# 3x3 convolutions of layer 1: two output columns from four products of combined columns and taps

## What was changed

The three taps of a row act on neighbouring columns. For output columns 2w and 2w+1 let a, b, c, d be the four input columns that they read, and k0, k1, k2 the taps of one row. The changed kernel forms four combined columns a-c, b+c, c-b, b-d and four combined taps k0, k0+k1+k2, k0-k1+k2, k2, multiplies them pairwise (summing over rows and input channels in PSUM as before) to m0..m3, and gets the two outputs as m0 + (m1+m2)/2 and (m1-m2)/2 - m3. It is used for `conv1` and `conv2`; the offsets keep their old form.

- POOL combines the taps once per image and convolution (`mix_weights`, 3 operations of 768 elements) and the columns of each block (`mix_columns`: 4 operations of 10 rows x 32 columns for each of the input channel halves, so 8 per block of `conv1` and 4 per block of `conv2`), in two buffers. The columns of blocks 0 and 1 are made during the sampling before.
- PE does 4 products x 3 rows (x 2 channel halves in `conv1`) of 256 columns into two PSUM banks; `p_four` gives two such pairs of banks in turn.
- ACT copies m1 out of PSUM (`second_half`), DVE forms the outputs in SBUF (`join`, 4 operations of 256 elements), and ACT's Silu then reads SBUF.
- DVE joins the first tile in the middle of `norm` (`meanwhile`).

```diff
+            def mix_weights(image, rows, outer_sum, even, part):
+                n = image * 6 + 3 * part
+                tt = nc.gpsimd.tensor_tensor
+                tt(outer_sum[:], rows[:, :, 0, :], rows[:, :, 2, :], add).then_inc(mixed_w, 1)
+                pool.wait_ge(mixed_w, n + 1)
+                tt(even[:], outer_sum[:], rows[:, :, 1, :], add).then_inc(mixed_w, 1)
+                tt(rows[:, :, 1, :], outer_sum[:], rows[:, :, 1, :], sub).then_inc(mixed_w, 1)
+                pool.wait_ge(mixed_w, n + 3)
+            def mix_columns(src, dst, rb, done):
+                pairs = src.rearrange("p h (w t) -> p h w t", t=2)[:, rows10(rb), :, :]
+                a, b = pairs[:, :, 0:W // 2, 0], pairs[:, :, 0:W // 2, 1]
+                c, d = pairs[:, :, 1:W // 2 + 1, 0], pairs[:, :, 1:W // 2 + 1, 1]
+                for j, (x, y, op) in enumerate(((a, c, sub), (b, c, add), (c, b, sub), (b, d, sub))):
+                    nc.gpsimd.tensor_tensor(dst[:, j, :, :], x, y, op).then_inc(done, 1)
+            def layer1(image):                     # POOL
+                pool.wait_ge(x1_ok, image * XPARTS + XPARTS)
+                pool.wait_ge(w1_in, image * 32 + 32)
+                mix_weights(image, rows1, outer1, even1, 0)
+                pool.wait_ge(bn1, image * BNS + 10)
+                for rb in range(2):
+                    columns1(rb, rb)
+                with pool.Fori(1, BLOCKS // 2) as r:
+                    for k in range(2):
+                        pool.wait_ge(conv_mm, image * BLOCKS + r * 2 + (k - 1))
+                        columns1(r * 2 + k, k)
+                pool.wait_ge(w2_in, image * 16 + 16)
+                mix_weights(image, rows2, outer2, even2, 1)
+                pool.wait_ge(s_ok, image * (4 * BLOCKS) + 12)
+                for rb in range(2):
+                    mix_columns(hz, turn2[rb], rb, mixed_x2)
+                with pool.Fori(1, BLOCKS // 2) as r:
+                    for k in range(2):
+                        pool.wait_ge(a2_mm, image * (2 * BLOCKS) + r * 4 + (2 * k - 2))
+                        mix_columns(hz, turn2[k], r * 2 + k, mixed_x2)
...
-            def conv1(n, rb, k):                   # PE
-                pe.wait_ge(conv_ev, n + 1)
-                for c in range(CC):
-                    for tap in range(9):
-                        i = mm(p_dec[:, k, :], c1_conv[:, c, tap, :],
-                               img[:, c, rows(rb, tap // 3), tap % 3:tap % 3 + W],
-                               start=c == 0 and tap == 0, stop=c == CC - 1 and tap == 8)
+            def conv1(image, rb, k):
+                n = image * BLOCKS + rb
+                pe.wait_ge(mixed_x1, n * (4 * CC) + 4 * CC)
+                pe.wait_ge(joined, tile1(image, rb) * 2 + 2)
+                for j in range(4):
+                    for c in range(CC):
+                        for y in range(3):
+                            taps = even1[:, 3 * c + y, :] if j == 1 else rows1[:, 3 * c + y, (0, None, 1, 2)[j], :]
+                            i = mm(four(k, j), taps, turn1[k][:, c, j, y:y + RB, :],
+                                   start=c == 0 and y == 0, stop=c == CC - 1 and y == 2)
+                    if j == 1:
+                        i.then_inc(second, 1)
                 i.then_inc(conv_mm, 1)
...
+            def conv2(image, rb, k, m):            # in the same way: 4 products x 3 rows of 256 columns
...
+            def conv1(image, rb, k):               # ACT
+                second_half(tile1(image, rb), k, half1)
+                act.wait_ge(joined, tile1(image, rb) * 2 + 6)
+                act.wait_ge(fuse_mm, image * BLOCKS + rb + 1)
+                fn(at1[:, k, :], pre1[:, k, :], ACT.Silu, bias=v1[:, 0:1]).then_inc(conv_ev, 1)
+            def second_half(tile, k, half):
+                act.wait_ge(second, tile + 1)
+                act.wait_ge(halves, tile * 2 + 2)
+                fn(half[:, 2, :], four(k, 1), ACT.Identity).then_inc(second_out, 1)
...
                 for c in range(cols):              # DVE, norm
                     counted(nc.vector.bn_aggr(mv[:, c, :], rows_stats(c)))
+                if meanwhile:
+                    meanwhile()
                 dve.wait_ge(gn_mm, image * (2 * NORMS) + (2 * use + 1))
...
+            def join(tile, k, half, to):
+                dve.wait_ge(second_out, tile + 1)
+                for s, op in enumerate((ALU.add, ALU.subtract)):
+                    tt(half[:, s, :], half[:, 2, :], four(k, 2), op).then_inc(halves, 1)
+                cols2 = to.rearrange("p (n t) -> p n t", t=2)
+                for s, (j, op) in enumerate(((0, ALU.add), (3, ALU.subtract))):
+                    dve.wait_ge(halves, tile * 2 + (s + 3))
+                    stt(out=cols2[:, :, s], in0=half[:, s, :], scalar=0.5, in1=four(k, j),
+                        op0=ALU.mult, op1=op).then_inc(joined, 1)
...
-                with dve.Fori(0, BLOCKS) as rb:
-                    copy_back(n0 + rb, rb)
+                with dve.Fori(0, BLOCKS // 2 - 1) as r:
+                    for k in range(2):
+                        join1(image, r * 2 + (k + 1), 1 - k)
+                        copy_back(n0 + r * 2 + k, r * 2 + k)
+                join1(image, BLOCKS - 1, 1)
+                copy_back(n0 + (BLOCKS - 2), BLOCKS - 2)
+                copy_back(n0 + (BLOCKS - 1), BLOCKS - 1)
```

More of the change, by code:

```diff
@@ L285, in two_layer_program, with four, tile1, tile2 @@
         CENTRE = [p_du[:, 3, :], p_y[:]]
+        TURNS = 3 * BLOCKS
+        def four(k, j):
+            return p_four[k][:, j // 2, PIX // 2 * (j % 2):PIX // 2 * (j % 2) + PIX // 2]
+        def tile1(image, rb):
+            return image * TURNS + rb
+        def tile2(image, rb, m):
+            return image * TURNS + rb * 2 + (BLOCKS + m)
         def rows(rb, shift):
@@ L729, in block2_sample @@
                 block2_out(n, rb, 0)
[L731 to L735, removed]
+            def conv2(image, rb, k, m):
+                n = image * BLOCKS + rb
+                pe.wait_ge(mixed_x2, n * 4 + 4)
+                pe.wait_ge(joined, tile2(image, rb, m) * 2 + 2)
+                for j in range(4):
+                    for y in range(3):
+                        taps = even2[:, y, :] if j == 1 else rows2[:, y, (0, None, 1, 2)[j], :]
+                        i = mm(four(m, j), taps[:, P * m:P * m + P], turn2[k][:, j, y:y + RB, :],
+                               start=y == 0, stop=y == 2)
+                    if j == 1:
+                        i.then_inc(second, 1)
                 i.then_inc(a2_mm, 1)
@@ L765, in layer1 @@
                 block1_sample(image, BLOCKS - 1, False, False)
-                conv1(n0, 0, 0)
+                pe.wait_ge(mixed_w, image * 6 + 3)
+                conv1(image, 0, 0)
                 norm_matmuls(image, 1, 2, same4)
@@ L790, in layer1 @@
                         for m in range(2):
-                            conv2(n0 + r * 2 + (k + 1), r * 2 + (k + 1), m)
+                            conv2(image, r * 2 + (k + 1), 1 - k, m)
                         for m in range(2):
@@ L798, in layer1 @@
                         begin(T, m)
-                    conv2(n0 + (BLOCKS - 1), BLOCKS - 1, m)
+                    conv2(image, BLOCKS - 1, 1, m)
                 for k in range(2):
@@ L1046, in block2_sample, with conv2 @@
                 block2_out(n, rb, 0)
[L1048 to L1051, removed]
+            def conv2(image, rb, k, m):
+                second_half(tile2(image, rb, m), m, half2)
+                act.wait_ge(joined, tile2(image, rb, m) * 2 + 6)
+                act.wait_ge(f2_mm, image * (2 * BLOCKS) + rb * 2 + 2)
+                fn(at2[:, k, m, :], pre2[:, m, :], ACT.Silu, bias=v2[:, m:m + 1]).then_inc(a2_ev, 1)
             def relu2(rb):
@@ L1082, in layer1 @@
                 act.wait_ge(gn_vec, image * NORM_VEC + (NORM_AT[1] + 1))
-                conv1(n0, 0)
+                conv1(image, 0, 0)
                 norm_root(image, 1, 2)
@@ L1110, in layer1 @@
                         for m in range(2):
-                            conv2(n0 + r * 2 + (k + 1), 1 - k, m)
+                            conv2(image, r * 2 + (k + 1), 1 - k, m)
                         relu2(r * 2 + (k + 1))
@@ L1118, in layer1 @@
                         begin(T, m)
-                    conv2(n0 + (BLOCKS - 1), 1, m)
+                    conv2(image, BLOCKS - 1, 1, m)
                 relu2(BLOCKS - 1)
@@ L1301, in tile_steps, with norm @@
                     assert k.n == CPER
-            def norm(image, use, cols, rows_stats, gain, shift):
+            def norm(image, use, cols, rows_stats, gain, shift, meanwhile=None):
                 done = [NORM_AT[use]]
```

74 lines of the change are left out of this document (55 added, 19 removed).

## The program it belongs to

```python
def dysnake_conv(x, p):
    kpad = p['conv0_w'].shape[-1] // 2
    a = silu(conv2d(x, p['conv0_w'], p['conv0_b'], pad=kpad))
    bx = dsconv(x, p['offx_w'], p['offx_b'], p['dscx_w'], p['dscx_b'], p['gnx_g'], p['gnx_b'], morph=0)
    by = dsconv(x, p['offy_w'], p['offy_b'], p['dscy_w'], p['dscy_b'], p['gny_g'], p['gny_b'], morph=1)
    cat = jnp.concatenate([a, bx, by], axis=1)
    return silu(jnp.einsum('bchw,oc->bohw', cat, p['fuse_w']) + p['fuse_b'][None, :, None, None])
...
h = dysnake_conv(x, p1)      # 256 channels in, 128 out
h = dysnake_conv(h, p2)      # 128 channels in, 256 out
return x + h
```

## The kernel as it stood

| what | value |
|---|---|
| median of 3 runs | 9163.33 us (9157.03 to 9166.36) |
| profiled execution, own time | 9172.35 us |
| its span, first to last instruction | 9170.5 us |
| PE busy, share of the span | 6918.6 us, 75% |
| DVE busy, share of the span | 7043.2 us, 77% |
| POOL busy, share of the span | 5403.4 us, 59% |
| mean granted TensorE clock, share of full speed | 0.735 |

### Profiler output for the unedited kernel

One profiled execution on the slowest core, in us unless ns is written; L12 is line 12 of the kernel. 1 busy time (PEld: TensorE's weight loads), 2 busy tenths in 40 slices (PEclk: granted clock), 3 DMA queues, 4 the chain that ended last, 5 costly groups with the idle time before them and its releaser, 6 DMA issues. The chain is left out here.

```text
span 9170.5 us, 79096 instructions
## 1 busy us (share of the span) xinstructions
PE 6918.6 (75%) x14768; PEld 2230.4 (24%) x14768; DVE 7043.2 (77%) x10881; ACT 3425.2 (37%) x4831; POOL 5403.4 (59%) x4162
## 2 busy tenths in 40 slices
PE   6676676899766667689976666668996666666899
PEld 1111111344211111134411111113441111111344
DVE  6999999832699999974179999997417999999741
ACT  4444444122444444421244444432124444443212
POOL 6888888000688888800068888880006888888000
PEclk6666666899666666699966666669996666665999
DMA  5666666000466666600056656660005665665000
GB/s 139 165 161 161 165 162 164 34 9 16 133 168 161 159 165 163 169 23 9 16 138 169 163 157 169 161 167 19 9 16 146 165 162 160 165 161 161 19 9 18
DMA packets 363844, 1072.06 MB, mean 117 GB/s; under 512 B 43056, under 2 KB 61880, under 8 KB 361400
## 3 DMA queue, kind: packets, MB, share of 16 engines
q1 hardware_dynamic: 363448, 1068.36, 43.1%
HBM read 992.69 MB, written 75.50 MB: 116 GB/s over the span
## 5 line engine op out<-in xcount | busy, mean ns | idle before, releaser
L456 POOL TENSOR_TENSOR arena<-arena 128x512 f32<-128x512 f32 x2048 | 2715.1, 1355 | 2226.7 <-DMA arena<-scr 2208.8
L447 POOL TENSOR_TENSOR arena<-arena 128x512 f32<-128x512 f32 x2048 | 2582.4, 1268 | 853.2 <-DVE arena L1300 357.4
L901 ACT ACTIVATE p_six<-arena,a_neg 128x512 f32<-128x512 f32 x1536 | 1033.1, 685 | 2366.7 <-DVE p_six L1272 1435.9
L534 PE MATMUL p_six<-arena,w_spread 32*128 32x512 f32 x1024 | 867.5, 939 | 524.2 <-DVE arena L1229 524.0
L553 PE MATMUL p_y<-arena,gather 128*32 128x512 f32 x4096 | 813.5, 879 | 38.2 <-POOL arena L447 36.8
L528 PE MATMUL p_misc<-arena,copy_b 32*128 32x512 f32 x512 | 528.8, 1133 | 238.9 <-ACT arena L883 233.6
L1462 DVE TENSOR_TENSOR arena<-arena,img 128x512 f32<-128x512 f32 x64 | 44.1, 693 | 735.7 <-ACT arena L1063 735.7
L1247 DVE TENSOR_TENSOR p_six<-p_six,arena 128x512 f32<-128x512 f32 x512 | 356.0, 695 | 296.0 <-ACT p_six L901 160.7
L883 ACT ACTIVATE arena<-p_misc 128x512 f32<-128x512 f32 x512 | 302.8, 591 | 640.8 <-PE p_misc L528 640.8
L528 PE MATMUL p_misc<-arena,copy_c 32*128 32x512 f32 x512 | 422.5, 917 | 131.7 <-DVE arena L1217 79.5
L513 PE MATMUL p_misc<-arena,w_bc 128*128 128x512 f32 x256 | 229.7, 1051 | 387.1 <-ACT arena L856 387.1
(11 more groups left out here) (163 smaller groups left out, 12646.9 us busy)
## 6 DMA issues: line engine op xcount, KB each, us to landing
arena<-scr SPq DMA_DIRECT2D x1536, 512.0 KB, 4.9
arena<-scr SPq DMA_DIRECT2D x512, 256.0 KB, 5.1
scr<-arena SPq DMA_DIRECT2D x448, 128.0 KB, 3.6
xt<-in_x_pair SPq DMA_DIRECT2D x64, 256.0 KB, 4.9
arena<-in_x SPq DMA_DIRECT2D x4, 4096.0 KB, 12.8
out<-arena SPq DMA_DIRECT2D x32, 512.0 KB, 2.7
wx<-in_block SPq DMA_DIRECT2D x8, 1920.0 KB, 8.6
c_dsc<-in_dsc SPq DMA_DIRECT2D x1, 768.0 KB
```

The lines of the kernel that those rows point to most:

```text
L447: nc.gpsimd.tensor_tensor(S[:, gi % 2, q, :], S[:, gi % 2, q, :], crep[:, buf, q, :], ALU.mult).then_inc(w_ready, 1)
L456: nc.gpsimd.tensor_tensor(g[:, gi % 2, q, :], du_s[:, q, :], brep[:, q, :], ALU.mult).then_inc(g_done, 1)
L534: mm(dec[:, q, :], w_spread[QS[q], gi % GPH, :], delta[QS[q], buf, gi // GPH, :], start=True, stop=True).then_inc(delta_mm, 1)
L901: fn(dec[:, q, :], src, ACT.Exp, scale=a_neg[:, gi:gi + 1]).then_inc(exp_done if q else exp0_done, 1)
```

## A guess before measuring

PE was taken to bound both convolution loops; per image 35.3 (conv1) plus 37.8 (conv2) less 8.3 at seams gave 64.8 us, 259 over four images, hence 8904 us against the median, range 8860 to 8975.

## Measured

Run time went down by 2.7%.

The changed kernel takes 8913.89 us (median of 4 runs, 8900.15 to 8919.24) against 9163.49 us for the kernel before: a ratio of 0.9727, 95% interval 0.9712 to 0.9741. The profiled execution's own time is 8918.40 us, its span 8916.6 us. Against the profiled execution of before that is 9172.4 - 8918.4 = 254 us.

A forecast was written before the change was run, and what follows sets the result against it.

The forecast's parts named there:

- sampling beside POOL, both runs: Two sampling stretches per image: DVE operations with two SBUF inputs slow beside POOL, costing 3.5 us (0 to 6).
- first norm: Norm after conv1's block 0: PE waits for DVE's aggregates, join and norm, keeping 1.0 of 5.04 us saved.
- conv1 of block 1, with the clock: Block behind the first norm: 5.04 us saved by shorter matmuls, less 3.0 us for PE's lowered clock.
- conv1 loop, six blocks and its end: Rest of conv1's loop: 5.04 us saved per block, less 1.8 us of PE waiting at its end.
- conv2, with the second norm: Tiles 1 to 15 save 37.8 us per image; the second norm adds +0.5 and its clock -1.5.
- Spacing: conv1 and conv2 loops: 256-column matmuls start 0.217 us apart, against 0.4294 before, weight loads hidden under the preceding matmul.
- The rival of open weight loads: Conv loops: loads not overlapped, spacing 0.407 us, kernel 9431 us; chance 0.04, shared with POOL above 2.98 us.
- POOL's operation: Column making for conv1 and conv2: 0.86 us per 320-element operation (0.675 to 1.89), hidden inside the loops.
- Clock after it: Behind the first norm: some 5.5 us of PE idling lowers its clock, costing 3.0 us (0 to 3.0).
- Second norm: conv2's first tile to tile 1: +0.5 us gained, then -1.5 for the clock after 2.6 us of PE idling.
- End of the conv1 loop: Ahead of block 7's fuse1: PE waits 1.8 us more (1.5 to 2.9) for join, Silu and ReLU.

The follow-up runs named there:

- second profile: The changed kernel run again unedited, on one chip with three of the follow-up kernels: 8920.28 us, ratio 0.9724.

## Review

### Why the prediction came out as it did

The mechanism was the predicted one and the time lay inside the range, but the sum came within 10 us by terms that missed on both sides, and that is luck.

| term, us per image | predicted | image 0 |
|---|---|---|
| sampling beside POOL, both runs | -3.5 | -2.5 and +0.2 |
| first norm | +1.0 | -0.2 |
| conv1 of block 1, with the clock | +2.0 | +2.3 |
| conv1 loop, six blocks and its end | +28.4 | +29.0 |
| conv2, with the second norm | +36.8 | +39.4 |
| sum | +64.8 | +68.3 |

- **Spacing** (0.217 predicted, 0.216 measured) was read from the scan's bursts of four and carried over to 48 matmuls. The loops, which hang on it, gave nearly all of the gain. The rival of open weight loads is out: at 256 and even at 128 columns the loads add next to nothing to the spacing (0.112 us at 128 columns, where half of 0.216 would be 0.108), though all use the same 128 rows. The Trainium skill's sentence that loads overlap only when they are for other row groups (TensorE: Matmul & The Clock Gate, "Part 3: Packing small matmuls", what overlaps and what doesn't) does not hold here. The same part, under "The mechanism", also lets a load for the background weight buffer be pulled ahead; the spacing of 0.112 agrees with that one.
- **POOL's operation**: 0.86 taken; from start to start 0.69 measured in the loops and 0.92 in the sampling. It stayed covered; POOL set the pace with 18 more operations per block, and not with 6.
- **First norm**, the step that failed: it counted join and copy in DVE's chain, and nearly hit them (from the last aggregate's end to the join's end 2.1 predicted, 1.8 measured). It then took the 1.2 us of the norm from the trace of before, although it had itself placed POOL beside DVE in the sampling and in the earlier trace rows. POOL starts on block 2 as soon as conv1 of block 0 is done, just where the norm is. The norm's end took 2.74 us (from 1843.38 to 1846.12), so instead of 1.0 us kept, 0.2 were lost. Without POOL there, 1.3 are kept (15.64 against 16.97).
- **Clock after it**: -3.0 taken; what block 1 lost against its 5.04 us was 2.7 in image 0, and between 1.3 and 3.0 over the four images.
- **Second norm**: +0.5 and -1.5 were taken. The terms given for it add up to 2117.9 and not 2118.2, so +0.8; measured was +1.3 (from tile 0 to tile 1 7.94 us instead of 9.20). In the first profile no clock was lost there; in the second profile of the same kernel it was, in each image. The -1.5 lay between two things that both occur, so which of them a profile shows is luck.
- **End of the conv1 loop**: 1.8 us predicted, 1.31 measured as PE's idle time ahead of the last fuse1.
- **Sampling**: the right mechanism, too dear: -3.5 for both runs, measured -2.3. The second run shows none in image 0.
- **What the sum left out**: 274.4 us less in layer 1, but 254.0 in the profiled execution's own time. 15.5 us are the five new stops in a scan that the change doesn't touch. The last 5 us lie in the scans of the first and third image and have no cause that I can show; the third took 1610.3 us here and 1604.3 in the second profile of the same kernel.

So layer 1 gained 15 us more than predicted (68.6 per image on the mean against 64.8), and the scans took 20 us. Of those 20 us the prediction had nothing: it priced only what the change touches.

### What to carry to other kernels

Read the cost of a smaller instruction from wherever the trace already has it in a burst, and by the spacing of starts, not by the length of a record: that one number carried this case. When work moves to an idle engine, ask what it runs beside at every seam, not only in the loops: operations on two elements here took as long as a whole operation of the other engine. And when a program gets longer, look for new stops in places that were not edited: here eight writes that do nothing took out five stops, some 15 us, where moving POOL's wait took out some 6.

### What the runs showed of the hardware that I had not expected

- VectorE stops for some 3 us at the jump back of the scan's loop, 20 times, in every kernel; and, depending on what stands in its program ahead of the last image, a second time behind each of the five jumps of that image's loop (13 to 16 us in all). In every stop a packet of 8 KB of the queue of instruction transfers starts, and with the second stop three such packets come at each jump instead of two. The Trainium skill (Advanced Engine Details and Errata, "ISA Cache") states that an engine's instruction cache has two lines of 256 instructions. A loop that touches one line more by where it starts would behave like this; no run here shows the lines.
- A VectorE operation of 0.16 us with two SBUF inputs took up to 0.70 beside GpSimd.
- Weight loads of 0.19 us stood 0.112 us apart under matmuls of 128 columns.
- After the same idle time of 2.1 us PE's clock fell in one execution of a kernel and not in another.
